# Two fused recurrent blocks on one core: the rolled loop of every engine written out

**Profile.** One profiled execution on the slowest core, in us unless ns is written; L12 is line 12 of the kernel. 1 busy time (PEld: TensorE's weight loads), 2 busy tenths in 40 slices (PEclk: granted clock), 3 DMA queues, 4 the chain that ended last, 5 costly groups with the idle time before them and its releaser, 6 DMA issues.

```text
span 1213.8 us, 29306 instructions
## 1 busy us (share of the span) xinstructions
PE 1156.3 (95%) x10564; PEld 842.0 (69%) x10564; DVE 909.8 (75%) x1978; ACT 796.9 (66%) x1529; POOL 609.6 (50%) x650
## 2 busy tenths in 40 slices
PE   2699999999999999999999999999999999999997
PEld 1468587786867768586686867768577785867766
DVE  2577788777777867778677776877778776887875
ACT  1376676667757666676667756676576766766674
POOL 2255554545555545555445655355555544555353
PEclk9899999999999999999999999999999999999999
DMA  5000000000000000000000000000000000000000
GB/s 232 9 2 10 1 10 10 11 10 11 3 9 11 10 12 10 2 10 11 11 10 2 10 12 10 9 11 10 3 10 10 10 10 3 10 10 10 1 11 10
DMA packets 17901, 17.14 MB, mean 14 GB/s; under 512 B 608, under 2 KB 16992, under 8 KB 17504
## 3 DMA queue, kind: packets, MB, share of 16 engines
q1 hardware_dynamic: 17760, 15.18, 3.7%
HBM read 10.98 MB, written 4.19 MB: 13 GB/s over the span
## 4 chain that ended last, share of the span: by engine, by line
PE 86%; ACT 9%; issue 3%; DVE 1%; DMA 1%; POOL 0%; SPq 0%; ACTq 0%; DVEq 0%; POOLq 0%
PE bank L981 13%; PE bank L932 9%; PE bank L942 7%; PE bank_s L963 7%; PE bank L923 5%; PE bank L890 5%; PE bank L952 5%; PE bank L902 5%; PE bank L896 3%; PE bank L915 3%; PE bank L831 3%; PE bank L991 3%; PE bank L885 2%; PE bank L800 2%; PE bank_s L966 2%
## 5 line engine op out<-in xcount | busy, mean ns | idle before, releaser
L675 DVE TENSOR_TENSOR ret<-bank_s,k_sb 128x1536 f32<-128x1536 f32 x128 | 224.8, 1756 | 91.4 <-PE bank L981 50.8
L346 POOL TENSOR_TENSOR urs<-uvar,mhalf 128x16 f32<-128x16 f32 x64 | 195.0, 3047 | 132.5 <-DVE uvar L691 132.5
L341 POOL TENSOR_TENSOR ret_abs<-ret_abs 128x512 f32<-128x512 f32 x128 | 163.0, 1273 | 174.8 <-ACT ret_abs L486 174.8
L486 ACT ACTIVATE ret_abs<-ret 128x1536 f32<-128x1536 f32 x128 | 190.2, 1486 | 57.3 <-DVE ret L675 53.8
L932 PE MATMUL bank<-slotsT,w_sb 128*128 128x128 f32 x1024 | 133.3, 279 | 0.0
L942 PE MATMUL bank<-w_sb,hact 128*128 128x128 f32 x1024 | 129.1, 277 | 0.9 <-ACT hact L481 0.9
L942 PEld LDWEIGHTS bank<-w_sb,hact 128*128 128x128 f32 x1024 | 121.7, 192 | 8.9 <-issue 6.6
L932 PEld LDWEIGHTS bank<-slotsT,w_sb 128*128 128x128 f32 x1024 | 123.1, 192 | 5.1 <-issue 0.5
L981 PE MATMUL bank<-ret,vrow 128*32 128x256 f32 (+1 forms) x2048 | 109.4, 331 | 0.0
L335 POOL TENSOR_SCALAR km<-kT,k_sb 128x256 f32<-128x256 f32 x128 | 66.6, 529 | 66.0 <-DVE kT L658 66.0
L981 PEld LDWEIGHTS bank<-ret,vrow 128*32 128x32 f32 x2048 | 55.2, 109 | 58.2 <-POOL ret_abs L341 19.1
(11 more groups left out here) (139 smaller groups left out, 2432.8 us busy)
## 6 DMA issues: line engine op xcount, KB each, us to landing
x_sb<-x SPq DMA_DIRECT2D x16, 256.0 KB, 3.0
w_sb<-w SPq DMA_DIRECT2D x2, 2048.0 KB, 15.0
out<-attn SPq DMA_DIRECT2D x16, 256.0 KB, 2.3
w_sb<-weights SPq DMA_DIRECT2D x1, 896.0 KB, 6.5
v_sb<-vectors SPq DMA_DIRECT2D x1, 852.0 KB, 7.6
k_sb<-consts SPq DMA_DIRECT2D x1, 530.0 KB, 3.7
slot_sb<-slot_rows SPq DMA_DIRECT2D x1, 256.0 KB, 8.4
```

Source lines behind the costliest of these rows:

```text
L341: pool.tensor_tensor(both[:, :, P:SEQ], both[:, :, P:SEQ], both[:, :, SEQ:3 * P], ALU.add)\
L346: pool.tensor_tensor(urs[:, j], uvar[:, j], mhalf[:], ALU.pow).then_inc(ready["urs"].sem, 1)
L486: act.activation(ret_abs[:, q % MR], ret[:, q % MR], ACT.Abs).then_inc(ready["ab"].sem, 1)
L675: dve.tensor_tensor(ret[:, q % MR], bank_s[:, :, 0:3 * P], causal.unsqueeze(1).broadcast_to([P, Q, 3 * P]), ALU.mult)\
```

**Starting point.**

- median of three runs: 1217.85 us (1217.27 to 1218.32)
- the profiled execution's own time: 1215.62 us
- its span: 1213.8 us
- mean granted TensorE clock: 0.989
- TensorE matmul (PE) busy: 1156.3 us (95%), 10,564 instructions
- TensorE weight load (PEld) busy: 842.0 us (69%)
- VectorE (DVE) busy: 909.8 us (75%), 1,978 instructions
- ScalarE (ACT) busy: 796.9 us (66%), 1,529 instructions
- GpSimd (POOL) busy: 609.6 us (50%), 650 instructions
- chain that ended last: PE 86%, ACT 9%, issue 3%, DVE 1%, DMA 1%
- instructions in all: 29,306

**Reference program.**

```python
x = L0_attn_x                                   # (32, 256, 128)
xn = layernorm(x)
s = tanh(beta * (sp + global(mean(sp)) + softmax(J(sp) @ sp.T / sqrt(128)) @ sp))   # sp = xn @ W_spin.T + b
g = silu(sigmoid(xr @ W_r) * (square(relu(xk @ W_k)) @ W_v))                        # xr, xk: mixes with the token before
x = x + s * g
xn = layernorm(x)
q, k, v = ...                                   # 16 heads, 8 wide for q and k, 16 for v
scores = (q @ k.T) * mask                       # causal decay mask
scores = scores / clip(abs(scores).sum(-1), 1, 50000)
ret = rms_normalized(scores @ v)
s = ((xn @ W_g + b_g) * ret) @ W_o + b_o
# soft mixture of 8 experts, 64 slots each, over 2 x 256 tokens
xr = rmsnorm(xn)
logits = xr @ slot_norm.T                       # (512, 8 * 64)
dispatch = softmax over the experts; combine = softmax over all slots
slots = dispatch.T @ xr
eo = gelu(slots @ w1 + b1) @ w2 + b2
g = silu(combine @ eo)
out = x + s * g
```

**Modification.** Each engine's 17 steps are written out by a Python loop, so that no hardware loop, register or branch is left. The order of tasks, the banks and the waits stay as they were; every pair's number is now a Python integer, and each wait's value a constant. SyncE's loop over the loads and stores is written out too.

```diff
         def since(eng, signal, p, k=0):
-            if not (isinstance(p, int) and p < 0):
+            if p >= 0:
                 eng.wait_ge(*signal(p, k))
 
-        def steps_of(eng, tasks, order):
-            def step(t, odd):
+        def steps_of(tasks, order):
+            for step in range(pairs + ages):
                 for name, k, age in order:
-                    p = t - age
-                    if not isinstance(p, int) or 0 <= p < pairs:
-                        tasks[name](p, (odd + age) % 2, k)
-
-            lead = ages + 2 + (pairs - ages) % 2
-            assert (pairs - lead) % 2 == 0
-            for t in range(lead):
-                step(t, t % 2)
-            with eng.Fori(0, (pairs - lead) // 2) as i:
-                step(2 * i + lead, lead % 2)
-                step(2 * i + (lead + 1), (lead + 1) % 2)
-            for t in range(pairs, pairs + ages):
-                step(t, t % 2)
+                    p = step - age
+                    if 0 <= p < pairs:
+                        tasks[name](p, p % 2, k)
...
-            with sp.Fori(0, pairs - 2) as p:
+            for p in range(pairs - 2):
                 sp.wait_ge(*ready["x1"](p + 1))
                 load_x(p + 2)
                 store(p)
...
-                    if isinstance(p, int) and not 0 <= p + later < pairs:
+                    if not 0 <= p + later < pairs:
                         continue
...
             def h(p, par, e):
-                if first(p):
+                if p == 0:
                     pe.wait_ge(loaded2.sem, 32)
```

More of the change, by code:

```diff
@@ L353, in dn @@
                 ins.then_inc(ready["dn"].sem, 1)
-            steps_of(pool, {"rstd": rstd_, "mixa": mixa, "sgT": sgT_, "rstd2": rstd2_, "rnorm": rnorm_, "km": km_,
+            steps_of({"rstd": rstd_, "mixa": mixa, "sgT": sgT_, "rstd2": rstd2_, "rnorm": rnorm_, "km": km_,
                             "add": add, "urs": urs_, "dn": dn}, ORDER["POOL"])
@@ L511, in zt_ @@
                 act.activation(zt[:], z[:], ACT.Tanh, scale=0.5).then_inc(ready["zt"].sem, 1)
-            steps_of(act, {"xnTc": xnTc, "sT": sT_, "eTc": eTc, "P": P_, "PTc": PTc, "sp": sp_, "tr": tr, "kr": kr, "tv": tv,
+            steps_of({"xnTc": xnTc, "sT": sT_, "eTc": eTc, "P": P_, "PTc": PTc, "sp": sp_, "tr": tr, "kr": kr, "tv": tv,
                            "xn2Tc": xn2Tc, "xn3Tc": xn3Tc, "E": E_, "CTc": CTc, "DTe": DTe, "Dc": Dc, "slc": slc,
@@ L760, in x2_ @@
                 dve.tensor_tensor(attn[:], attn[:], x1[par][:], ALU.add).then_inc(ready["x2"].sem, 1)
-            steps_of(dve, {"stat": stat_, "xn": xn_, "mix": mix_, "gbias": gbias_, "srowc": srowc, "smax": smax_,
+            steps_of({"stat": stat_, "xn": xn_, "mix": mix_, "gbias": gbias_, "srowc": srowc, "smax": smax_,
                            "srec": srec_, "field": field, "ka": ka_, "rv": rv_, "rvg": rvg, "prod": prod, "x1": x1_,
@@ L1010, in o @@
                 ins.then_inc(filled["o"].sem, 1)
-            steps_of(pe, {"xnT": xnT_, "s": s, "global": global_, "e": e, "srow": srow_, "score": score, "PT": PT,
+            steps_of({"xnT": xnT_, "s": s, "global": global_, "e": e, "srow": srow_, "score": score, "PT": PT,
                           "local": local, "r": r, "k": k_, "v": v, "xn2T": xn2T_, "xn3T": xn3T_, "qk": qk, "vg": vg, "L": L,
@@ L1015, in _ @@
                           "row": row, "gatedT": gatedT_, "o": o}, ORDER["PE"])
-def first(p):
-    return isinstance(p, int) and p == 0
 def _constants():
```

**After the run.** Change in run time: -1.7%.

With every engine written out the kernel takes 1197.26 us (median of four runs, 1196.55 to 1197.50) beside 1217.6 us for the kernel before: a ratio of 0.9831, 95% interval 0.9814 to 0.9848, or 20.3 us less.

A forecast was written before the change was run, and what follows sets the result against it. The prediction took TensorE, busy 95% of the span, to bound the kernel. Removing five jumps at 4.0 us each gave 1217.85 - 20.0 = 1197.9 us, range 1194.5 to 1202, with start and drain unchanged.

The forecast's parts named there:

- Five jumps at 4.0 us each, 20.0 us: TensorE, steps 5 to 15: 734.96 us against 715.0 us at 71.50 us a step; removing five loop jumps saves 20.0 us.
- About 2.4 us of it is TensorE idle with nothing to wait for: Before a step's first matmuls (L908), TensorE idles five times for 12.4 us, 2.41 us in one such place.
- About 1.5 us of it is a slower clock, which falls during the gap: Behind one jump's gap, four L923 matmuls take 3.46 us against 1.98 us, about 1.5 us more, put to the clock.
- Registers and waits on register values cost little: Removing register arithmetic for the waits is worth little: 71.50 us a step in both looped and written-out code.
- The jumps of the other engines lie off the path: Loop jumps of engines other than TensorE lie off the path; no time was counted for them.
- Seventeen steps of code fetch hardly more than the loop did, so no new stall appears: Instruction queues: 17 written steps instead of 7, but loop code was refetched each pass (1.61 MB on q8), so fetching hardly grows.
- The rival, a stall in each step and 1245 us: Straight code runs out of fetched instructions once a step, adding 47 us over 12 steps, about 1245 us; slower: chance 0.02.

**Why the prediction was right.**

The forecast was 1197.9 us (1194.5 to 1202) and the kernel took 1197.26 us. The main cause of the measured gain of 20.3 us: TensorE, busy 96% of the span, no longer jumps back five times. Each jump cost about 4 us, some 2.5 us of idle time and, behind four of the five, 1.7 us of slow clock. With all engines but TensorE written out the kernel took 1217.3 us, the kernel before 1217.1 us in the same comparison, so this engine's loop alone takes the gain back; with only TensorE written out it took 1199.08 us.

- **Five jumps at 4.0 us each, 20.0 us, read from the distance of equal matmuls in steps 5 and 15.** Right: that distance fell by 20.12 us. With two jumps instead of five the kernel took 1203.85 us, with none 1197.73 us.
- **About 2.4 us of it is TensorE idle with nothing to wait for.** Right: 12.4 us in five idle times before, none after. The time goes with fetching code anew: TensorE's taken branch lasts 3.5 to 3.9 us in the trace of before, and in each of the five a packet of 16,384 bytes arrives on the instruction queue q8; a branch not taken lasts 0.08 us and has none. With TensorE's loop the queue moves 98 packets, without it 87, whether the other engines loop or not. By the Trainium skill, "Runtime: NRT & Kernel Launch", section "Instruction fetch mechanics", code comes in blocks of 16 KiB in sequence, and a taken branch to a block that is no longer held must wait for its fetch. The packets agree in size (16,384 bytes), and the one inside each branch agrees with the wait; how much of the branch is the packet and how much something else, no run separates. The Trainium skill's "Advanced Engine Details and Errata", section "Control Flow Timing", gives a compare-and-branch about 108 ns. The branch that is not taken agrees roughly (0.08 us); for a jump back over a long body the measured 3.3 to 3.9 us decide.
- **About 1.5 us of it is a slower clock, which falls during the gap.** Right in kind, a little small for one jump, and not right on when it falls. The granted clock goes to 0.50 for some 3.5 us and costs 1.7 us, but behind only four of the five jumps. In the trace of before it never fell in the gap: at the first jump TensorE restarted at 1.00 and the fall came about 1.2 us later, at the third it came at the restart. Pauses of 2.4 us put in the same places of a program without a jump brought 1218.9 us and a clock of 0.83 over 10 us behind four of them (0.66 behind the fourth, where it did fall in the pause); pauses of 1.3 us left the clock at 1.00, and the kernel took 1204.3 us. The Trainium skill, "TensorE: Matmul & The Clock Gate", section "Part 1: The HAM clock gate", lists an idle TensorE at half its clock, 1.2 GHz. The records agree on the level, and in the trace of before not on the gap itself, where the clock still stands at 1.00 through 2.4 us.
- **Registers and waits on register values cost little.** Right: where TensorE alone loops, its steps without a jump take 71.48 to 71.49 us with their register arithmetic, and those of the changed kernel 71.48 us without any. With a single pass of twelve steps the kernel took 1197.73 us, but that says nothing of register arithmetic, which the built program no longer held.
- **The jumps of the other engines lie off the path.** Nearly: with their loops kept and TensorE written out the kernel took 1.8 us more (1199.08 against 1197.26), 1.2 us of it between steps 5 and 15 in the trace. This term was set at nothing. Beside TensorE's own jumps the medians show no such addition (1217.3 us with TensorE's loop alone, 1217.1 us with all). In the traces TensorE's five idle times sum to 12.4 us with all engines looping and to 11.2 us with its loop alone, but the latter has one slow stretch more.
- **Seventeen steps of code fetch hardly more than the loop did, so no new stall appears.** Right: 1.80 MB after, 1.96 MB before on both instruction queues, and every step of the changed kernel from 5 to 15 takes 71.48 or 71.49 us. The rival, a stall in each step and 1245 us, did not occur.

What stays open: why one jump of the kernel before, with 2.67 us of idle time, had no slow stretch, and one pause of 2.64 us had one of double length. It seems to change from execution to execution: of 13 further executions of the kernel before, three took 1213.1 to 1213.5 us at a mean clock of 0.991 and the others 1216.8 to 1217.8 us at 0.987 to 0.989, a gap of some two slow stretches; that these three held fewer of them is an inference. Open too is where the 0.04 us a step comes from that the other engines' loops add in steps without a jump.

**What to carry to other kernels.**

Before unrolling, measure the distance between equal instructions of the engine that bounds the kernel, with a jump between them and without one: here that difference times the number of jumps was the whole gain, and register arithmetic added nothing to it. If code size matters, write out only the bounding engine (18.0 of 20.3 us here), or make a pass longer, as the idle time at a jump was the same for a body of two and of four steps. A loop that runs only once is no test of register arithmetic: count the instructions in the trace first. Where TensorE stops in a dense stream, look at the granted clock behind the stop: here idle times of 2.4 us cost another 1.7 us in that way, and those of 1.3 us nothing.

**What the runs showed of the hardware.**

- The slow clock began between 0.4 us before and 1.4 us after TensorE's restart. A pause of 1.25 to 1.4 us brought none in five cases, while idle times of 2.1 to 2.7 us at pauses or jumps brought it in 15 of 17 cases (before: four of five; TensorE's loop alone: five of five; two jumps: one of two; long pauses: five of five).
- TensorE's taken branch over a body of two or four steps lasted 3.3 to 3.9 us in twelve cases, each with one packet of 16,384 bytes on its instruction queue; a branch not taken lasted 0.08 to 0.09 us.
- A jump back cost TensorE 2.1 to 2.3 us of idle time when it jumped alone and 2.3 to 2.7 us when all engines looped in passes of two steps (11.2 and 12.4 us for five). With passes of four steps and all engines looping it was 2.3 us both times, so it is not shown that the others' jumps make the difference.
- A 256-byte DMA used as a signal from TensorE to itself by way of SyncE kept TensorE idle for 1.28 us, and two of 128 bytes, one after the other, for 2.44 us (6.4 and 12.2 us for five).
